# Waiting for the residual add instead of the quantization before the next output-projection tile

### What is the reference?

```python
x = x + _L0_attn_ref(_layernorm(x, axis=-1), wq, wkv, wo, bo)
x = x + _L0_ffn_ref(_layernorm(x, axis=-1), w_gate, w_up, w_down)
```

```python
scale = jnp.maximum(jnp.max(jnp.abs(xb), axis=-1, keepdims=True) / 6.0, 1e-12)
idx = jnp.searchsorted(_MID, jnp.abs(xb / scale))
q = _GRID[idx] * jnp.sign(xn) * scale
...
h = silu(fp4_linear(x, w_gate)) * fp4_linear(x, w_up)
return fp4_linear(h, w_down)
```

### What does the change do?

The tensor queue's wait in `mm_wo` for tiles 1 to 3 is set to the semaphore value of the residual add of tile t-1, instead of the value after the whole vector work of tile t-1. Nothing else moves; the instructions are the same and in the same order on each engine.

```diff
@@ -619,8 +619,9 @@
             p.on("scalar", s5)
 
+            vres_vqs = []
             for t in range(TPC):
-                vprev = sV.n
+                vprev = vres_vqs[t - 1] if t > 0 else 0
                 pw = sP.take(1)
 
                 def mm_wo(e, t=t, vprev=vprev, tw2=tw2):
@@ -644,6 +645,7 @@
                     last.then_inc(sP.h, 1)
                 p.on("tensor", mm_wo)
                 vq = sV.take(1)
+                vres_vqs.append(vq)
 
                 def v_res(e, t=t, pw=pw):
                     e.wait_ge(sP.h, pw)
```

### What did one profiled run look like?

How to read it: one execution, slowest core, us unless ns; L and a number is a source line. 1 busy time by engine, 2 the same in 40 slices (tenths; PEclk the granted TensorE clock), 3 DMA queues, 4 the chain that set the end, 5 groups by cost and what they waited for, 6 DMA issues and landing times.

```text
span 11272.7 us, 59746 instructions; the slowest of 8 cores (11149.1 to 11272.7 us)
## 1 busy us (share of the span) xinstructions
PE 3832.1 (34%) x17006; PEld 1606.7 (14%) x17280; DVE 6270.3 (56%) x7717; ACT 1235.1 (11%) x1878; POOL 239.1 (2%) x445
## 2 busy tenths in 40 slices
PE   0000333333333333333324444444445443344443
PEld 0000111111111111111101111111112111111111
DVE  8999444444444444444435765555765556765556
ACT  0000111111111111111100000000000000000000
POOL 0000000000000000000000000000000000000000
PEclk9999766566666555655556667666666676677776
DMA  3111111111111111111031001111001111011110
GB/s 73 42 48 49 33 34 34 34 34 34 34 34 34 34 32 33 34 34 34 32 83 38 18 29 37 37 37 39 17 30 37 37 37 34 21 32 37 37 37 28
DMA packets 547445, 408.76 MB, mean 36 GB/s; under 512 B 479280, under 2 KB 479280, under 8 KB 546096
## 3 DMA queue, kind: packets, MB, share of 16 engines
q10 hardware_dynamic: 469184, 113.87, 4.8%
q0 software_dynamic: 51872, 189.30, 4.5%
q1 hardware_dynamic: 26064, 101.76, 2.9%
HBM read 118.53 MB, written 180.88 MB: 27 GB/s over the span
## 4 chain that ended last, share of the span: by engine, by line
DVE 48%; PE 16%; DMA 15%; issue 6%; DVEq 6%; ACT 4%; ACTq 4%; SPq 0%; POOLq 0%; PEldq 0%; POOL 0%
DVE bfar L278 10%; DVE bfar L271 10%; DMA bfar<-hqs 8%; PE ps L455 7%; DVE ps L262 3%; DVE ps L265 3%; DVE bfar L267 3%; DVE far L254 3%; PE ps L632 3%; DVEq L282 3%; DVE bfar L287 3%; DMA hqs<-bfar 2%; ACT bfar L538 2%; PE ps L744 2%; DVE bfar L781 2%
## 5 line engine op out<-in xcount | busy, mean ns | idle before, releaser
L455 PE MATMUL ps<-bfar 128*128 128x512 bf16 x3009 | 752.2, 415 | 2365.4 <-DMA bfar<-xn1s 2361.2
L278 DVE SCALAR_TENSOR_TENSOR bfar<-ps,bfar 128x1024 bf16<-128x1024 f32 (+2 forms) x1232 | 1500.5, 1218 | 95.8 <-issue 4.3
L767 PE MATMUL ps<-bfar 128*128 128x512 bf16 (+1 forms) x3011 | 792.0, 432 | 1348.4 <-ACT bfar L756 1342.5
L829 PE MATMUL ps<-bfar 128*128 128x512 bf16 x2759 | 751.4, 420 | 1233.4 <-DMA bfar<-hqs 1229.2
L271 DVE SCALAR_TENSOR_TENSOR bfar<-ps,bfar 128x1024 bf16<-128x1024 f32 (+2 forms) x924 | 1125.5, 1218 | 71.3 <-issue 2.6
L744 PE MATMUL ps<-bfar 128*128 128x512 bf16 (+1 forms) x3011 | 789.6, 431 | 635.9 <-DVE far L849 266.9
L632 PE MATMUL ps<-bfar 128*128 128x512 bf16 x992 | 364.8, 544 | 1516.9 <-DVE bfar L287 1241.9
L849 DVE TENSOR_TENSOR far<-far,ps 128x1024 f32<-128x1024 f32 x64 | 78.2, 1221 | 1305.7 <-PE ps L829 1106.8
L455 PEld LDWEIGHTS ps<-bfar 128*128 128x128 bf16 x3072 | 320.6, 105 | 2796.4 <-issue 2601.8
L470 DVE CAST bfar<-ps 128x512 bf16<-128x512 f32 x384 | 265.9, 693 | 730.5 <-PE ps L455 730.5
L781 DVE TENSOR_TENSOR bfar<-ps,bfar 128x2816 bf16<-128x2816 f32 x64 | 197.9, 3092 | 756.7 <-PE ps L767 557.5
(11 more groups left out here) (67 smaller groups left out, 3346.4 us busy)
## 6 DMA issues: line engine op xcount, KB each, us to landing
hqs<-bfar POOLq DMA_DIRECT2D x64, 704.0 KB, 3.4
far<-x SPq DMA_DIRECT2D x64, 512.0 KB, 6.4
x1s<-far POOLq DMA_DIRECT2D x64, 512.0 KB, 2.9
far<-x1s SPq DMA_DIRECT2D x64, 512.0 KB, 6.7
out<-far POOLq DMA_DIRECT2D x64, 512.0 KB, 3.3
xn1s<-bfar POOLq DMA_DIRECT2D x64, 256.0 KB, 2.3
aos<-bfar POOLq DMA_DIRECT2D x64, 256.0 KB, 2.3
xqs<-bfar POOLq DMA_DIRECT2D x64, 256.0 KB, 2.3
```

What stands on the lines that cost most here:

```text
L278: e.scalar_tensor_tensor(out=g, in0=u, scalar=t, in1=g, op0=ALU.is_gt, op1=ALU.add)
L455: last = e.matmul(ps[:, col:col + 512], lhs_fn(k), rhs_fn(k), start=(k == 0), stop=(k == 7))
L767: last = e.matmul(ps[:, ns:ns + nw], bfv(F_XQT + k * CHUNK + t * 128, [[1, 128]]), bfv(WUQ + k * FI + ns, [[1, nw]]), start=(k == 0), stop ...
L829: last = e.matmul(ps[:, PS_DN + t * DM + half * 512: PS_DN + t * DM + half * 512 + 512], bfv(F_HQT + sl * 512 + t * 128, [[1, 128]]), bfv( ...
```

### How fast was the old version?

| | before |
|---|---|
| time, median of 3 runs | 11282.53 us (11281.38 to 11305.34) |
| profiled execution, its time | 11274.77 us |
| profiled execution, span of the slowest core | 11272.7 us |
| spans of the 8 cores | 11149.1 to 11272.7 us |
| VectorE busy | 6270.3 us (56%) |
| TensorE busy, matmuls | 3832.1 us (34%) |
| ScalarE busy | 1235.1 us (11%) |
| mean granted TensorE clock, die 0 / die 1 | 0.701 / 0.681 |

### What was predicted before the run?

The prediction took a chain alternating between VectorE and TensorE in the output projection as the bound: 662.9 us idle, less 357 us for tile 0, left 48 x 6.3 = 302 us saved; 11282.5 - 302 = 10980 us, range 10935 to 11025 us.

### What happened to the run time?

The kernel now needs 2.7% less time.

| | before | after |
|---|---|---|
| time, median | 11281.95 us (11199.16 to 11305.52, 10 runs) | 10972.29 us (10896.72 to 10996.53, 9 runs) |
| ratio to before | | 0.9731, 95% interval 0.9697 to 0.9764 |
| span of the profiled execution | 11272.7 us | 10892.0 us |
| spans of the 8 cores | 11149.1 to 11272.7 us | 10826.7 to 10892.0 us |
| mean granted clock, die 0 / die 1 | 0.701 / 0.681 | 0.707 to 0.711 on all cores |

A forecast was written before the change was run, and what follows sets the result against it.

The forecast's parts named there:

- 6.3 us for each of 48 tiles: Output projection, tiles 1 to 3 of 16 chunks: VectorE's idle time before the residual add saved, 302 us in all.
- the term for tile 0: Output projection, tile 0: VectorE's wait on the aos transfers stays, 22.3 us a chunk, 357 us over 16 chunks.
- The 0.1 us of issue: Before the residual add of each of the 48 tiles: about 0.1 us of VectorE idle time stays for issue.
- the matmuls being the last thing VectorE waits for: Output projection, tiles 1 to 3: after quantization VectorE's add waits only for the 18 matmuls, idle 7.4 us in one case.
- enough vector work to hide them: Tiles 1 to 3: matmuls start some 25 us before quantization ends and take about 7 us, so finish before the add.
- slower PSUM operations: VectorE's PSUM operations beside running matmuls might slow, costing far less than the projections' 580 us; no own chance given.
- an overlap of 7 us: Output projection: matmuls run beside VectorE's work for only 7 us in 32.
- strongest contrary case: Next chunk's projections: matmuls up to 0.19 us slower each, 580 us, ending near 11560 us; little weight, slower overall 0.01.
- the 26 us that were named: Before the next chunk's projections: TensorE finishes its last tile earlier and rests some 26 us longer.
- the 696 us that had been set as a bound: Forecast for tile 3 alone released early: VectorE's wait before the projections' evictions stays at 664 to 696 us.

### Why was the prediction right?

**The cause.** Before, each of the output-projection tiles 1 to 3 waited on TensorE for the whole quantization of the tile before it, though the PSUM columns it writes are free as soon as the residual add has read them. VectorE then stood idle while those 18 matmuls ran. With the wait set to the add, they run beside the layer norm that follows it, and the next add comes 25 us later. VectorE's idle time before the add fell from 656.9 to 344.1 us (means of the 8 cores), and from 64 waits to 16 (those of tile 0); that is 313 us, and the kernel became 309.7 us faster (11281.95 to 10972.29 us).

**The sum.** The prediction took 6.3 us for each of 48 tiles, 302 us in all, and named 10980 us; 10972.29 us were measured. The traces give 313 / 48 = 6.5 us. The small error is in the term for tile 0, which was taken out of the idle time: 22.3 us from a single chunk, where the mean of all chunks is 343.6 / 16 = 21.5 us on the slowest core of the changed kernel. The 0.1 us of issue that was left for each of the 48 tiles isn't there either: all the idle time that remains is tile 0's. That the forecast came within 8 us is in part luck, since the measured gain is known only to 266 to 342 us, and the kernel before had a median of 11281.95 us in one set of runs and 11247.1 us in another.

**That all of it comes back.** It rested on the matmuls being the last thing VectorE waits for, and on enough vector work to hide them. Both were shown. With tile 1 alone released early the kernel had 0.9913 of the time before, with tile 3 alone 0.9931, and the idle time before the add fell by 109 and 99 us: each tile brings its own share. Tile 2 was not released alone; the trace of the kernel before gives it 103 us. With the matmuls of these tiles doubled, the changed kernel had 0.9726 of the time before, against 0.9731 without; the kernel before, with the same doubling, had 1.0213. The matmuls have left the chain, with room for as many again.

**That VectorE is not disturbed.** The prediction gave little weight to slower PSUM operations, and counted on an overlap of 7 us in which they might occur. In the changed kernel that overlap falls on the layer norm: no PSUM operation of the quantization runs beside these matmuls on any core, so nothing could be slowed there. With the matmuls doubled some do, and they keep their time: the first of them in each tile took 1233 ns on the mean in the 273 cases in which it ran beside matmuls, and 1233 ns in the kernel before. They work in columns 2048 to 3071, the matmuls write 3072 to 4095. The Trainium skill, "PSUM — Partial Sum Buffer", section "PSUM bank collisions raise a hardware error", says that two engines on different banks run clean; with its 512 float32 values to a bank these columns are different banks. Clean means without an error there, and says nothing of speed; the 1233 ns are this case's own figure for that.

**The way in which it might have failed.** The prediction's strongest contrary case was that TensorE, with a longer rest ahead of the next chunk, would run the projections at a lower rate. The rest did grow, by 17 us in a chunk (on core 7 from 76.1 to 93.5 us), not by the 26 us that were named: the matmuls of tile 3 used to end right at their add, and now end 18 us ahead of it. The 192 matmuls behind it took 43.9 us before and 43.0 us after, so nothing was lost; in all 128 cases of the changed kernel they took 42.9 to 44.6 us. In other kernels they did take 50 to 53 us on some cores, at a granted clock of 0.81. With tile 3 alone released this raised VectorE's wait for the projections to 725 to 773 us on four cores, above the 696 us that had been set as a bound for it. But with tile 1 alone released, where the rest is as short as before, two cores waited 752 and 757 us, and the kernel before has such chunks too.

**The profiled pair says more than the change did.** The two profiled spans differ by 380.7 us, the medians by 309.7. Most of the rest is clock: the execution before had a mean granted clock of 0.68 on the slower die, the one after 0.707 to 0.711. On the slowest cores VectorE's wait before the add fell by 662.9 - 343.6 = 319 us, and its wait for the projections by 730.5 - 668.5 = 62 us, since core 4 of the kernel before ran the projections of seven chunks at a mean granted clock of 0.79 to 0.85. On die 0 alone, 0.701 before, the median span went from 11172.1 us to about 10848 us, 324 us less.

### What carries over to other kernels?

When all work of an engine counts on one semaphore, the value "taken so far" is an easy wait to write and often one that asks too much: ask which instruction last reads what the waiting one overwrites, and wait for that. The gain can be read before the change, as the idle time that the busier engine spends on this wait, less the part that a transfer sets (here tile 0); it comes back in full when that engine is on the chain and the work fits beside what it does next. Doubling the moved work before and after the change is a cheap test of whether it has left the chain. Look in the timeline at what really runs beside the moved work: a mean over all operations of a kind also counts those that never met it.

### What did the runs show of the hardware?

The granted clock has three values in the traces of these six kernels: 0.50 (1.2 GHz), 1.00 (2.4 GHz) and, in five of the six, 0.81 between them. The projections met the 0.81 in some chunks of some cores, whether the kernel had the change or not. Of the 768 stretches of 192 matmuls, 604 took 42.9 to 44.6 us, 135 took 46.5 to 52.9 us, and 29 lay between. This adds up to about 110 us over a whole execution (VectorE's waits for the projections are 664 to 780 us). In the changed kernel with doubled matmuls core 3 waited 779.6 us and core 1 667.9 us, and their spans are 10991.4 and 10904.5 us. It is a likely reason why single runs of one kernel lie up to 1% apart here, but only one execution of each kernel was traced, so that is not shown. It takes several runs to size a change of 100 us.

The Trainium skill, "TensorE: Matmul & The Clock Gate", section "Seeing it yourself", tells of a peak-current limiter that takes a die to 13/16 of 2.4 GHz once three of its cores run dense matmuls, and 13/16 is the 0.81 of these windows. It says that the whole die is held there while the load lasts. The waits here don't decide that: in the kernel before, cores 4 and 5 waited 731 and 719 us for the projections, and cores 6 and 7 of the same die 674 and 671 us, but the traces don't tell which cores ran their projections at the same moment. What sets it off was not tried.
